# Row loads of a routed expert stage: a ring of four buffers with a copy, or one buffer that the transposes read

## The edit

The ring of four slots and the copy by VectorE are gone. The load of tile g writes `rows` itself and waits until the transposes of tile g-1 are done (xT_ps). The transposes wait for the load instead of the copy. SyncE issues three loads first; in its loop it issues the load of tile g+3 and then the store of tile g, and the last two stores stand behind the loop.

```diff
--- before.py
+++ after.py
@@ -838,8 +838,7 @@
 def routed_experts(nc, sb, psum, sem, wffn, w_raw, w_hi, w_lo, xg, yg, route, wsh_hi, wsh_lo, ident, NT, CAP):
 
     with ExitStack() as ctx:
-        RING = 4
-        ring = sb("ring", [P, RING, S, H], F32, ctx)
+        LAG = 3
         rows = sb("rows", [P, S, H], F32, ctx)
         x_hi = sb("x_hi", [P, KC, 2 * T], R32, ctx)
         x_lo = sb("x_lo", [P, KC, 2 * T], R32, ctx)
@@ -856,7 +855,6 @@
         w_split = sem("e_w_split", ctx)
         w_ready = sem("e_w_ready", ctx)
         landed = sem("e_landed", ctx)
-        copied = sem("e_copied", ctx)
         xT_ps = sem("e_xT_ps", ctx)
         xh_ready = sem("e_xh_ready", ctx)
         xs_ready = sem("e_xs_ready", ctx)
@@ -890,30 +888,29 @@
             @block.sync
             def _(sp):
                 sp.sem_inc(stored, 32)
-                def load(g, slot):
+                def load(g):
                     row = sp.value_load(route["tile_row"][0:1, bass.ds(g, 1)], min_val=0, max_val=E * CAP - T)
-                    sp.dma_start(ring[:, slot], xg[bass.ds(row, T), :].rearrange("(s p) h -> p s h", p=P)).then_inc(landed, 16)
-
-                for g in range(RING):
-                    load(g, g)
-                    sp.wait_ge(landed, 16 * (g + 1))
-                tiles = sp.value_load(route["first"][0:1, E:E + 1], min_val=1, max_val=NTILE - 4)
-                with sp.Fori(0, tiles) as g:
-                    sp.wait_ge(copied, g + 1)
+                    sp.wait_ge(xT_ps, g)
                     sp.sem_inc(passed["sp"], 1)
-                    row = sp.value_load(route["tile_row"][0:1, bass.ds(g + RING, 1)], min_val=0, max_val=E * CAP - T)
-
-                    sp.wait_ge(landed, g * 16 + 16 * RING)
-                    sp.sem_inc(passed["sp"], 1)
-                    sp.dma_start(ring[:, bass.ds(g % RING, 1)].rearrange("p o s h -> p (o s) h"),
-                                 xg[bass.ds(row, T), :].rearrange("(s p) h -> p s h", p=P)).then_inc(landed, 16)
+                    sp.dma_start(rows[:, :, :], xg[bass.ds(row, T), :].rearrange("(s p) h -> p s h", p=P)).then_inc(landed, 16)
+
+                def store(g):
                     sp.wait_ge(y_ready, g + 2)
                     sp.sem_inc(passed["sp"], 1)
                     sp.wait_ge(stored, g * 16 + 32)
                     sp.sem_inc(passed["sp"], 1)
                     sp.dma_start(yg[bass.ds(g * T, T), :].rearrange("(s p) h -> p s h", p=P),
                                  y[:, bass.ds(g % 2, 1)].rearrange("p o (s h) -> p (o s) h", s=S)).then_inc(stored, 16)
-                sp.wait_ge(landed, tiles * 16 + 16 * RING)
+
+                for g in range(LAG):
+                    load(g)
+                tiles = sp.value_load(route["first"][0:1, E:E + 1], min_val=E, max_val=NTILE - 4)
+                with sp.Fori(0, tiles - (LAG - 1)) as g:
+                    load(g + LAG)
+                    store(g)
+                for i in range(LAG - 1):
+                    store(tiles - (LAG - 1) + i)
+                sp.wait_ge(landed, tiles * 16 + 16)
                 sp.sem_inc(passed["sp"], 1)
                 sp.wait_ge(stored, tiles * 16 + 32)
                 sp.sem_inc(passed["sp"], 1)
@@ -1029,13 +1026,6 @@
                 ffn.start_vector(nc)
                 nc.vector.sem_inc(y_ready, 1)
 
-                def copy_rows(g):
-                    dve.wait_ge(landed, g * 16 + 16)
-                    dve.wait_ge(xT_ps, g)
-                    if not isinstance(g, int):
-                        dve.sem_inc(passed["dve"], 1)
-                    nc.vector.tensor_copy(rows[:, :, :], ring[:, bass.ds(g % RING, 1)].rearrange("p o s h -> p (o s) h")).then_inc(copied, 1)
-
                 def low_x(g):
                     cols = bass.ds((g % 2) * T, T)
                     dve.wait_ge(xh_ready, g + 1)
@@ -1047,16 +1037,12 @@
                     ffn.hidden_rest(nc, dve, g, r)
                     low_x(g + 1)
                     ffn.hidden0(nc, dve, g, r)
-                    copy_rows(g + 2)
                     ffn.low_rest(nc, dve, g, 0)
                     ffn.low0(nc, dve, g, 0)
 
 
                 link(chosen_rows(nc, link, route, moved, there))
-                dve.wait_ge(landed, 16)
-                nc.vector.tensor_copy(rows[:, :, :], ring[:, 0]).then_inc(copied, 1)
                 low_x(0)
-                copy_rows(1)
 
                 def expert(e, p, first):
                     expert_tiles(dve, e, tile, tile)
@@ -1068,7 +1054,7 @@
             def _(pe):
                 ffn.start_tensor(pe)
                 def transpose(g):
-                    pe.wait_ge(copied, g + 1)
+                    pe.wait_ge(landed, g * 16 + 16)
                     for k in range(KC):
                         for s in range(S):
                             last = nc.tensor.transpose(psX[:, k * T + s * P:k * T + (s + 1) * P],
```

## The program it belongs to

```python
# attention output s comes from xn (layer norm of x), then:
def _L0_ffn_ref(hidden_states, gate_w, sgate_w, w13, w2, shared_gate_up_w, shared_down_w):
    TOP_K = 4
    ...
    x = hidden_states.reshape(-1, H)
    E = gate_w.shape[0]
    shared = _silu_and_mul(x @ shared_gate_up_w.T) @ shared_down_w.T
    shared = shared * jax.nn.sigmoid(x @ sgate_w.T)
    router_logits = x @ gate_w.T
    routing_weights = jax.nn.softmax(router_logits.astype(jnp.float32), axis=-1)
    topk_w, topk_ids = jax.lax.top_k(routing_weights, TOP_K)

    def body(acc, ew):
        w13_e, w2_e, e = ew
        coef = jnp.sum(jnp.where(topk_ids == e, topk_w, 0.0), axis=-1)
        h = _silu_and_mul(x @ w13_e.T)
        acc = acc + (h @ w2_e.T).astype(jnp.float32) * coef[:, None]
        return (acc, None)
    ...
x = L0_attn_x                      # (4, 1024, 256) float32
xn = _layernorm(x, axis=-1)
s = _L0_attn_ref(xn, L0_attn_Wq, L0_attn_Wk, L0_attn_Wv, L0_attn_Wu, L0_attn_Wo)
g = _silu(_L0_ffn_ref(xn, L0_ffn_gate_w, ...))
x = x + s * g
```

## Baseline

| what | value |
|---|---|
| time, median of 3 runs | 790.53 us |
| the profiled execution's own time | 789.88 us |
| its span | 788.2 us |
| TensorE matmuls (PE) busy | 664.5 us, 84% |
| VectorE (DVE) busy | 538.4 us, 68% |
| ScalarE (ACT) busy | 357.9 us, 45% |
| GpSimd (POOL) busy | 383.0 us, 49% |
| loads of rows (ring<-xg) | 75 of 256 KB, 2.5 / 2.7 / 5.3 us to landing (least, median, most) |
| stores of y (yg<-y) | 71 of 256 KB, 2.2 us to landing (median) |

### Profiler output for the unedited kernel

How to read it: one execution, slowest core, us unless ns; L and a number is a source line. 1 busy time by engine, 2 the same in 40 slices (tenths; PEclk the granted TensorE clock), 3 DMA queues, 4 the chain that set the end, 5 groups by cost and what they waited for, 6 DMA issues and landing times. The chain is left out here.

```text
span 788.2 us, 18640 instructions
## 1 busy us (share of the span) xinstructions
PE 664.5 (84%) x4520; PEld 604.7 (77%) x4521; DVE 538.4 (68%) x1542; ACT 357.9 (45%) x822; POOL 383.0 (49%) x466
## 2 busy tenths in 40 slices
PE   3969969968960089898999989999969999999994
PEld 2957947857850089898999989999958888888883
DVE  5685695684786257878766766777634777676776
ACT  3436426426431045555555555565533344334342
POOL 0027547457366426666333333345026766666761
PEclk9989989979985579999999999999989999999997
DMA  5453844835755344655544545554443543445532
GB/s 175 150 185 128 270 157 155 268 128 168 250 199 201 139 129 155 192 185 194 187 155 151 166 142 164 166 157 129 134 146 87 154 128 109 132 138 143 150 113 78
DMA packets 95453, 125.31 MB, mean 159 GB/s; under 512 B 9264, under 2 KB 84400, under 8 KB 95280
## 3 DMA queue, kind: packets, MB, share of 16 engines
q1 hardware_dynamic: 80384, 78.82, 31.0%
q0 software_dynamic: 15024, 46.02, 18.7%
HBM read 64.25 MB, written 52.17 MB: 148 GB/s over the span
## 5 line engine op out<-in xcount | busy, mean ns | idle before, releaser
L313 POOL DMA_INDIRECT xg<-w_raw,row_b x128 | 128.8, 1006 | 135.9 <-issue 91.8
L1188 POOL DMA_INDIRECT ye<-yg,row x128 | 129.9, 1015 | 92.1 <-issue 38.5
L829 POOL CAST w_hi<-w_raw 128x256 fp32r<-128x256 f32 x75 | 32.8, 480 | 143.5 <-PE e_psD L727 139.5
L1074 PE MATMUL e_psX<-ident,rows 128*128 128x128 f32 x288 | 45.3, 281 | 46.7 <-DVE rows L1057 38.4
L739 ACT CAST e_hm_s<-e_hm 64x256 fp32r<-64x256 f32 x71 | 28.8, 406 | 102.8 <-PE e_psD L727 102.8
L1074 PEld LDWEIGHTS e_psX<-ident,rows 128*128 128x128 f32 x288 | 33.0, 142 | 50.6 <-DVE rows L1057 38.8
L1224 ACT CAST h_hi<-h 128x512 fp32r<-128x512 f32 (+1 forms) x48 | 29.8, 620 | 74.2 <-DVE h L1251 68.1
L834 POOL TENSOR_TENSOR w_lo<-w_raw,w_hi 128x256 fp32r<-128x256 f32 (+1 forms) x75 | 60.3, 837 | 1.2
L1042 DVE TENSOR_TENSOR x_lo<-e_psX,x_hi 128x512 f32 (+1 forms) x72 | 49.8, 692 | 11.7 <-ACT x_hi L989 9.5
L753 DVE TENSOR_TENSOR e_hm<-e_psM,e_sgm 64x256 f32<-64x256 f32 x71 | 30.3, 426 | 33.1 <-ACT e_sgm L734 30.0
L758 DVE TENSOR_TENSOR e_hm_s<-e_hm,e_hm_s 64x256 fp32r<-64x256 f32 x71 | 37.2, 524 | 20.2 <-ACT e_hm_s L739 19.0
(11 more groups left out here) (208 smaller groups left out, 2322.3 us busy)
## 6 DMA issues: line engine op xcount, KB each, us to landing
ring<-xg SPq DMA_DIRECT2D x75, 256.0 KB, 2.7
yg<-y SPq DMA_DIRECT2D x71, 256.0 KB, 2.2
w_raw<-wffn POOLq DMA_DIRECT2D x19, 640.0 KB, 4.7
xin<-x SPq DMA_DIRECT2D x18, 256.0 KB, 3.3
xnd<-xn SPq DMA_DIRECT2D x16, 256.0 KB, 2.2
xT_hi<-xs_hi SPq DMA_DIRECT2D x16, 256.0 KB, 2.9
xT_lo<-xs_lo SPq DMA_DIRECT2D x16, 256.0 KB, 3.3
yg<-zero SPq DMA_DIRECT2D x16, 256.0 KB, 3.1
```

The lines of the kernel that those rows point to most:

```text
L313: nc.gpsimd.indirect_dma_start(xg, bass.IndirectOffsetOnAxis(ap=row_b[:, t, k:k + 1].bitcast(mybir.dt.uint32), axis=0), xrow[:, t, :], Non ...
L1074: last = nc.tensor.transpose(psX[:, k * T + s * P:k * T + (s + 1) * P], rows[:, s, k * P:(k + 1) * P], ident[:, :])
L1188: nc.gpsimd.indirect_dma_start(ye[:, p, s, k, :], None, yg, bass.IndirectOffsetOnAxis(ap=row4[:, m * S + s, k:k + 1].bitcast(mybir.dt.uint ...
```

## Measured

Change in run time: +8.4%.

The changed kernel takes 856.39 us (median of 4 runs, 854.86 to 861.04) beside 791.1 us for the kernel before on the same chip (788.91 to 792.53): a ratio of 1.0838, with a 95% interval of 1.0812 to 1.0864. It is 65 us slower, and the prediction of 845 us (815 to 868) had the way, the place and nearly the size.

What follows compares the result with a forecast made beforehand. TensorE sets the routed stage's pace; each load behind a store waiting for y makes 5.0 against 4.15 us a tile: 60 us over 71 tiles, less 1 us for the start, is 849 us, taken as 845, range 815 to 868.

Steps and rivals of the forecast that it cites:

- TensorE waits for the rows: Routed stage: a tile's rows land 6.9 us after the down product, against 4.5 us when TensorE wants them.
- One such delay is paid in every two tiles: Routed stage loop: 4.16 + 2.7 + 3.07 = 9.9 us serves the down product two tiles on, 5.0 us a tile.
- The delay from store to load is mostly waiting: SyncE's 2.2 us from store to load is mostly waiting, not its own work, and might shrink below 0.5 us.
- the forecast's strongest way to 780 us: Transposes, issue and landing (0.6 + 0.5 + 2.7 us) fit the bare 3.8 us tile; late copies and start gained; faster: chance 0.05.
- 5.0 us a tile: Routed stage: forecast pace after the change, against 4.15 us before, adding 60 us over 71 tiles.
- The pace before: Routed stage of the kernel before: transposes from 275.1 to 573.4 us for 72 tiles, taken as 4.15 us a tile.
- The 4 us that it took off for late copies: Last step of the total: 849 us lowered to 845, as some late copies were counted in the 4.15 us.
- SyncE's delay from store to load: In SyncE's loop: y stored at 404.49, next load out at 406.68, within the 4.16 us after the down product.
- 4.8 us a tile: Routed stage: the possible pace if SyncE's loop has fewer steps; with late landings 5.2 us instead.
- median landing of 2.7 us: Row load: time from issue to landing, 2.7 us in the loop's sum; late landings take up to 5.3 us.
- The start: Stage start: x's first low part no longer waits for a copy and transposes, saving about 1 us (0.52 + 0.60).
- The copy is off the path at the full pace: VectorE's 0.52 us copy per tile is steadily off the path, though late copies waited 18.2 us in all for rows.

## Looking back

### Why the prediction was right, and which terms were off

**The main cause: the loads go out one tile less ahead, and so SyncE issues each behind a store that becomes ready too late for it.** The changed kernel is 65 us slower (856.39 against 791.1 us, ratio 1.0838, 1.0812 to 1.0864). SyncE takes its transfers in program order. In the changed loop the load of tile g+4 stands behind the store of tile g, and y of tile g is ready only 3.8 us in the mean, and 3.1 us in a tile without any wait, before the rows of tile g+4 are transposed at the pace of the kernel before. From y to the store it takes 0.58 us, from there to the load's issue 1.87 us, and to the transposes another 3.17 us in the mean, 5.6 us together. With the lead alone put back, that is, the loads four tiles ahead instead of three and still a single buffer without the copy, the kernel took 790.92 us (ratio 0.9998, 0.9974 to 1.0021). With the ring and the copy kept and only the loads put three tiles ahead, it took 921.71 us. So the lead (how many tiles ahead a load goes out), and not the number of buffers, is the cause. At the shorter lead, one buffer without a copy is even 65 us faster than four with it (856.39 against 921.71 us).

**"TensorE waits for the rows": right.** The transposes waited 62.7 us for row transfers inside the stage (50 waits), against 8.2 us for late copies before. With the loads four ahead it is 10.9 us.

**"One such delay is paid in every two tiles": right, and shown by its slope.** The forecast closed the loop from a down product over y, store, load, landing and transposes to the down product two tiles on. With SyncE's loop steps moved ahead of the store's wait, and nothing else, the delay from store to load fell from 1.87 to 0.65 us (medians), and the kernel took 812.7 us: 43.7 us less, where 1.22 / 2 x 71 makes 43 us. By the means (1.87 to 0.74 us) the delay itself accounts for about 40 us, and a granted clock that dipped less for the rest. The slope agrees with one delay in two tiles; one in every tile would be 80 us or more.

**"The delay from store to load is mostly waiting", the forecast's strongest way to 780 us: wrong.** In the changed kernel it was never under 1.6 us, and 1.88 us (419.22 to 421.10 us) even where the transposes that the load waits for had ended 2.5 us before its issue; it fell to 0.65 us only when steps of SyncE's loop were moved out of it.

**The size: 5.0 us a tile was forecast, 5.17 us was measured** (in the profiled execution, which took 861.04 us; if all of its 4.7 us above the median lie in this stage, the median one has about 5.1 us, an estimate). Several terms were off, partly against each other.
- The pace before was taken as 4.15 us a tile, 298.3 us over 72 tiles; from the first transposes to the last there are 71 steps, 4.20 us each. With 4.20 us the forecast's own sum gives 846 us instead of 849 us. The 4 us that it took off for late copies have no ground, as setting 5.0 us in place of the whole pace before takes them away already. The two slips nearly cancel, by luck: they leave 845 us.
- 402.52 us, which the forecast counts as the end of a down product, is the start of the next product; the down product ended at 402.68 us. This makes one of its terms 0.16 us too long and another 0.16 us too short, and drops out of the loop.
- SyncE's delay from store to load was taken as 2.19 us from the kernel before and was 1.87 us. The changed loop has a fixed address and one wait with its counter step less ahead of the load; which of these shortened it is not shown. The forecast named this possibility (4.8 us a tile).
- From a load's issue to the transposes it was 3.17 us in the mean instead of the median landing of 2.7 us. The landing alone took 3.0 us in the mean (up to 4.9 us), in the kernel before as well. A loop that waits for every landing pays this mean with its tail; in the kernel before, the transposes came 5.0 us after the load's issue in the mean, and the ring absorbed most of it. The Trainium skill's page "DMA: Bandwidth & Descriptors", section "Anatomy of one DMA — SWDGE (gpsimd) path", has a fit of about 2.0 us plus the bytes divided by 436,000 (in us); for 256 KB this is an estimate of 2.6 us, for another queue path than this one. The trace's median of 2.7 us agrees, its mean of 3.0 us lies above it. The same section says that a transfer's semaphore wait is served on the issuing sequencer before dispatch; the traces agree, as the load behind the waiting store goes out after it in every kernel here.
- The clock wasn't in the sum. Between 278 and 660 us the granted clock was 0.91 to 0.97 of full speed (2.4 GHz), and some tiles' matmuls took 0.41 us instead of 0.28 us, as at the level of 1.2 GHz at the start of the stage; before, it was 1.00 from 320 us on. It fell while TensorE idled about a fifth of the time. From transposes to the end of the down product it took 3.56 us instead of 3.33 us before (3.23 us in the forecast's tile), which is 0.12 us a tile or 8 us in all. It is the clock: in the 61 tiles that stayed at the full clock it took 3.28 us, as before, and in the ten that met the lower level 5.25 us in the mean, the stage's first tile among them. The three other executions, with a higher mean clock (0.931 to 0.937 against 0.921), were 3 to 6 us faster. In the kernel with the ring kept and three ahead, the clock was down to 0.80 between 570 and 620 us and this part took 3.97 us; this and the 4.15 us from load to transposes, copy included, are why it took 921.7 us and not the 845 to 880 us that were expected.
- The start gained nothing, where 1 us was forecast. The first low part of x no longer waits for a copy, but the first load took 4.9 us to land (issued at 272.38 us, transposes at 277.34 us), 0.7 us after VectorE's preparation of the row numbers had ended. From that preparation's first instruction to the first psM it was 8.36 us, and 8.10 us before.

**The copy is off the path at the full pace: as forecast.** VectorE lost 36 us of busy time in the kernel with loads four ahead (502.1 against 538.4 us), and the time stayed (0.9998). No run took away the copy alone or the ring alone at this lead, so only their sum is shown to be nothing. The late copies before waited 18.2 us for rows, but what TensorE felt of it, 8.2 us, came back as 10.9 us of waits for the transfers themselves; in the stage the copy can have cost no more than the first, and the single buffer no more than the second. The forecast's way to 780 us had counted on winning the late copies; the waits that are left come from late landings. Where the load is late anyway, the copy does lie on the path: with the ring kept and three ahead, landing and copy took 4.15 us to the transposes instead of 3.17 us.

### What to carry to other kernels

When a queue issues loads and stores in program order, count the lead of a load from the event that the store ahead of it waits for, not from when its buffer comes free. Where a load and a store become ready at about the same time, the load that the slowest engine waits for goes first; one tile more of lead did this here without a byte of memory more, and gave back 65 us. And before a ring is removed, ask separately what its slots and what its lead are worth.

### What was not expected of the hardware

- SyncE's own steps between two issues are not small. From a store to the next load it took 1.87 us in the changed kernel and 2.19 us with the ring's address (medians), with a loop's end, a read of a row number and semaphore steps between; with the read and the loop's end moved ahead, 0.65 us. Which of these steps costs what was not separated.
- In these kernels TensorE's granted clock was lower the more it waited, and so waiting cost more than itself. In the slowest kernel the same 4520 matmuls showed 714.8 us of busy time, against 664.5 us before and 663.9 us with the loads four ahead. None of the changed kernel's waits for rows inside the stage was longer than 2.6 us, and the clock dipped all the same.
